# Layer 1's causal mask of the row maxima: from mask products on TensorE to additions on VectorE, with a new order of steps

## The edit

For r >= 2 the MXM steps are gone from TensorE's list, and MAX itself signals that its banks are filled. VectorE adds the mask in the accumulators, to the two diagonal blocks of both heads at once (128 x 512 elements, in place), waits for that addition, and then reduces as before. For r = 0 and 1 nothing of the computation changes. The lists of steps of all five queues are in a new order, in layer 0 too: the mask load comes before the first weights, `wo0` is split later, layer 1's MAX steps stand in pairs more often, and loads of layer 1's pieces are in another sequence. The diff, with the lists cut to layer 1's part of TensorE and VectorE and to the start of the DMA queue:

```diff
@@ ORDERS, "sp" @@
-        IDX:0 LUT XL:0 XL:1 LOAD:qk0 IDX:1 MASKS LOAD:qkv1 LOAD:v0 IDX:2 LOAD:wo0 IDX:3 STK:0:0 STK:0:1 STK:0:2 STK:0:3
-        NM:0:0 NM:0:1 STK:1:0 STK:1:1 STK:1:2 STK:1:3 LOAD:dn1_1 LOAD:dn1_0 NM:1:0 NM:1:1 LOAD:dn1_3
...
+        IDX:0 LUT XL:0 XL:1 MASKS LOAD:qk0 LOAD:v0 IDX:1 IDX:3 IDX:2 STK:0:0 STK:0:1 STK:0:2 LOAD:wo0 STK:0:3 LOAD:qkv1
+        NM:0:0 NM:0:1 STK:1:0 STK:1:1 STK:1:2 STK:1:3 LOAD:wo1 NM:1:0 NM:1:1 LOAD:dn1_0 LOAD:dn1_2 LOAD:dn1_3 LOAD:gu1_0
...
@@ ORDERS, "pe" @@
...
-        G:2:0 G:2:1 D:1:4 D:1:5 WARM:8 G:2:2 VR:2 G:2:3 G:2:4 CT:2 D:2:0 G:2:5 MAX:2:0 MXM:2:0 MAX:2:1 D:2:1 X:3
-        MXM:2:1 G:2:6 MAX:2:2 MXM:2:2 MAX:2:3 MXM:2:3 D:2:2 NM:2:0 QK:3 MAX:2:4 MXM:2:4 G:2:7 D:2:3 D:2:4 D:2:5
-        ST:2:0 MAX:2:5 MXM:2:5 G:2:8 MAX:2:6 MXM:2:6 G:2:9 ST:2:1 MAX:2:7 MXM:2:7 G:2:10 NM:2:1 PV:2:0 ST:2:2 ST:2:3
-        D:2:6 D:2:7 G:2:11 D:2:8 ST:2:4 ST:2:5 PV:2:1 G:2:12 D:2:9 ST:2:6 MAX:3:0 MXM:3:0 PV:2:2 MAX:3:1 ST:2:7
-        MXM:3:1 G:2:13 MAX:3:2 MAX:3:3 MXM:3:2 MXM:3:3 G:3:0 D:2:10 D:2:11 MAX:3:4 NM:3:0 PV:2:3 MXM:3:4 G:3:1 VR:3
-        G:3:2 ST:3:0 MAX:3:5 MXM:3:5 D:2:12 G:3:3 ST:3:1 CT:3 D:2:13 MAX:3:6 MAX:3:7 MXM:3:6 MXM:3:7 D:3:0 G:3:4
-        D:3:1 TR:2 NM:3:1 PV:3:0 ST:3:2 ST:3:3 D:3:2 G:3:5 G:3:6 ST:3:4 ST:3:5 PV:3:1 G:3:7 D:3:3 D:3:4 ST:3:6
-        ST:3:7 PV:3:2 G:3:8 G:3:9 D:3:5 D:3:6 D:3:7 G:3:10 G:3:11 OT:2 PV:3:3 D:3:8 G:3:12 D:3:9 TR:3 PROJ:2 OT:3
-        G:3:13 D:3:10 PROJ:3 D:3:11 D:3:12 D:3:13
...
+        OT:0 G:0:5 PV:1:2 D:1:2 D:1:3 PROJ:0 D:0:4 D:0:5 PV:1:3 TR:1 G:1:4 OT:1 G:1:5 X:2 PROJ:1 QK:2 G:2:0 WARM:8 D:1:4
+        D:1:5 G:2:1 G:2:2 VR:2 G:2:3 CT:2 G:2:4 D:2:0 MAX:2:0 MAX:2:1 D:2:1 G:2:5 MAX:2:2 MAX:2:3 G:2:6 X:3 D:2:2 NM:2:0
+        MAX:2:4 QK:3 D:2:3 G:2:7 ST:2:0 D:2:4 ST:2:1 MAX:2:5 G:2:8 MAX:2:6 D:2:5 ST:2:2 PV:2:0 MAX:2:7 ST:2:3 D:2:6
+        G:2:9 NM:2:1 D:2:7 G:2:10 G:2:11 ST:2:4 ST:2:5 PV:2:1 G:2:12 D:2:8 ST:2:6 ST:2:7 G:2:13 MAX:3:0 MAX:3:1 PV:2:2
+        D:2:9 D:2:10 D:2:11 MAX:3:2 MAX:3:3 PV:2:3 G:3:0 VR:3 G:3:1 NM:3:0 G:3:2 D:2:12 CT:3 D:2:13 MAX:3:4 MAX:3:5
+        G:3:3 G:3:4 MAX:3:6 ST:3:0 D:3:0 D:3:1 D:3:2 MAX:3:7 ST:3:1 G:3:5 G:3:6 ST:3:2 ST:3:3 D:3:3 G:3:7 NM:3:1 G:3:8
+        D:3:4 D:3:5 TR:2 G:3:9 ST:3:4 ST:3:5 PV:3:0 G:3:10 G:3:11 PV:3:1 ST:3:6 ST:3:7 PV:3:2 G:3:12 OT:2 PV:3:3 D:3:6
+        D:3:7 TR:3 D:3:8 D:3:9 PROJ:2 OT:3 G:3:13 D:3:10 D:3:11 PROJ:3 D:3:12 D:3:13
...
@@ ORDERS, "dve" @@
...
-        MAX:2:0 MAX:2:1 X:3 MAX:2:2 MAX:2:3 H:2:3 G:2:5 H:2:4 G:2:6 H:2:5 MAX:2:4 QK:3 H:2:6 ROT:3 G:2:7 MAX:2:5
-        G:2:8 MAX:2:6 MAX:2:7 H:2:7 G:2:9 ROTLO:3 H:2:8 G:2:10 H:2:9 G:2:11 MAX:3:0 H:2:10 MAX:3:1 H:2:11 G:2:12
-        MAX:3:2 MAX:3:3 H:2:12 G:2:13 MAX:3:4 G:3:0 H:2:13 G:3:1 LT:3 MAX:3:5 YF:2 G:3:2 MAX:3:6 G:3:3 MAX:3:7 G:3:4
-        TR:2 H:3:3 G:3:5 H:3:4 G:3:6 H:3:5 H:3:6 G:3:7 G:3:8 H:3:7 G:3:9 H:3:8 G:3:10 H:3:9 H:3:10 G:3:11 OT:2
-        G:3:12 H:3:11 TR:3 YA:2 OT:3 H:3:12 G:3:13 YA:3 H:3:13 YF:3
...
+        YF:1 G:2:0 YA:1 G:2:1 LNS:3 ROTLO:2 LT:2 G:2:2 G:2:3 G:2:4 LNN:3 MAX:2:0 MAX:2:1 MAX:2:2 MAX:2:3 X:3 H:2:3 H:2:4
+        MAX:2:4 G:2:5 G:2:6 QK:3 H:2:5 H:2:6 ROT:3 MAX:2:5 MAX:2:6 G:2:7 MAX:2:7 H:2:7 G:2:8 G:2:9 ROTLO:3 H:2:8 H:2:9
+        G:2:10 G:2:11 H:2:10 H:2:11 G:2:12 MAX:3:0 MAX:3:1 G:2:13 MAX:3:2 MAX:3:3 H:2:12 G:3:0 LT:3 H:2:13 G:3:1 G:3:2
+        YF:2 MAX:3:4 MAX:3:5 G:3:3 MAX:3:6 G:3:4 MAX:3:7 H:3:3 H:3:4 G:3:5 G:3:6 H:3:5 H:3:6 G:3:7 G:3:8 H:3:7 TR:2
+        G:3:9 H:3:8 G:3:10 H:3:9 OT:2 TR:3 G:3:11 H:3:10 H:3:11 YA:2 OT:3 G:3:12 G:3:13 H:3:12 H:3:13 YA:3 YF:3
...
@@ -197,7 +191,7 @@
 def filled_by(s):
 
     kind, r, j = s
-    if kind == "MAX":
+    if kind == "MAX" and r < B:
         return ("MXM", r, j)
     if kind == "ST" and r < B:
         return ("STM", r, j)
@@ -221,6 +215,7 @@
 
 
 CHUNK_LO_NTH = {e: order_of(e, "WLO") for e in ("dve", "pool")}
+MAX1_NTH = order_of("dve", "MAX", lambda s: s[1] >= B)
 MAX_HALF_NTH = order_of("dve", "MAX", lambda s: s[2] % HALF == HALF - 1)
 HI_NTH = {e: order_of(e, "HI") for e in ("act", "pool")}
 LO_NTH = {e: order_of(e, "LO") for e in ("dve", "pool")}
@@ -368,6 +363,7 @@
         neg_half_set, table_loaded = sem("neg_half_set"), sem("table_loaded")
         masks_loaded, const_loaded, ones_set = sem("masks_loaded"), sem("const_loaded"), sem("ones_set")
         comb_cleared, mxt_cleared, mx_done = sem("comb_cleared"), sem("mxt_cleared"), sem("mx_done")
+        max_masked = sem("max_masked")
         comb_in_dram, comb_spread = sem("comb_in_dram"), [sem(f"comb_spread{n}") for n in range(3)]
         idx_loaded = [sem(f"idx_loaded{n}") for n in range(N_CHUNKS)]
         diff_done, bits_done = sem("diff_done"), sem("bits_done")
@@ -613,9 +609,11 @@
                     for blk, at, keys in ((1, P, S), (0, 0, P)):
                         for r2 in range(2):
                             rows = slice(64 * r2, 64 * r2 + 48)
-                            pe.matmul(banks(s)[:, r2, at:at + keys],
+                            mm = pe.matmul(banks(s)[:, r2, at:at + keys],
                                       stk[rows, 0, j, blk * P:(blk + 1) * P], stk[rows, 1, j, 0:keys],
-                                      start=blk == 1, stop=False, skip_group_check=True)
+                                      start=blk == 1, stop=r >= B, skip_group_check=True)
+                    if r >= B:
+                        mm.then_inc(unit_ready, 1)
                 elif kind == "MXM":
 
                     if r == 0 and j == 0:
@@ -957,6 +955,13 @@
                     unit_filled(dve, s)
                     at = 2 * HALF * (j // HALF)
                     heads = slice(at + j % HALF, at + 2 * HALF, HALF)
+                    if r >= B:
+
+
+                        diag = banks(s)[:, :, 0:3 * P].rearrange("p r (a c) -> p r a c", c=P)[:, :, 0:3:2, :]
+                        dve.tensor_tensor(diag, diag, maskb[:, 0:1, :].unsqueeze(1).broadcast_to([P, 2, 2, P]), ALU.add)\
+                            .then_inc(max_masked, 1)
+                        dve.wait_ge(max_masked, MAX1_NTH[r, j] + 1)
                     dve.tensor_reduce(mx3[:, heads, :], banks(s)[:, :, 0:3 * P].rearrange("p r (a c) -> p r a c", c=P),
                                       AX.X, ALU.max).then_inc(read_out(s), 1)
                     if j % HALF == HALF - 1:
```

More of the change, by code:

```diff
@@ L116 @@
-        OUT:3
+        IDX:0 LUT XL:0 XL:1 MASKS LOAD:qk0 LOAD:v0 IDX:1 IDX:3 IDX:2 STK:0:0 STK:0:1 STK:0:2 LOAD:wo0 STK:0:3 LOAD:qkv1
+        NM:0:0 NM:0:1 STK:1:0 STK:1:1 STK:1:2 STK:1:3 LOAD:wo1 NM:1:0 NM:1:1 LOAD:dn1_0 LOAD:dn1_2 LOAD:dn1_3 LOAD:gu1_0
+        ROPE LOAD:gu1_4 LOAD:gu1_6 LOAD:gu1_3 LOAD:gu1_1 LOAD:dn1_4 LOAD:dn1_1 LOAD:gu1_5 LOAD:dn1_5 LOAD:gu1_2
+        LOAD:dn1_6 STK:2:0 KEEP:2 STK:2:1 SPREAD:2:0 STK:2:2 STK:2:3 NM:2:0 SPREAD:2:1 SPREAD:2:2 NM:2:1 STK:3:0 STK:3:1
+        STK:3:2 STK:3:3 NM:3:0 KEEP:3 SPREAD:3:0 SPREAD:3:1 SPREAD:3:2 NM:3:1 OUT:2 OUT:3
@@ L117 @@
     """,
     "pe": """
[L119 to L123, removed]
@@ L124 @@
-        V:1 D:0:2 MAX:1:6 MAX:1:7 MXM:1:6 MXM:1:7 G:1:2 ST:1:0 STM:1:0 NM:1:1 D:0:3 ST:1:1 ST:1:2 STM:1:1 STM:1:2
-        G:1:3 TR:0 ST:1:3 PV:1:0 STM:1:3 OT:0 D:1:0 PV:1:1 ST:1:4 ST:1:5 STM:1:4 STM:1:5 G:0:4 D:1:1 G:0:5 PV:1:2
-        ST:1:6 ST:1:7 STM:1:6 STM:1:7 D:1:2 D:1:3 PROJ:0 D:0:4 D:0:5 PV:1:3 TR:1 G:1:4 OT:1 G:1:5 X:2 PROJ:1 QK:2
-        G:2:0 G:2:1 D:1:4 D:1:5 WARM:8 G:2:2 VR:2 G:2:3 G:2:4 CT:2 D:2:0 G:2:5 MAX:2:0 MXM:2:0 MAX:2:1 D:2:1 X:3
-        MXM:2:1 G:2:6 MAX:2:2 MXM:2:2 MAX:2:3 MXM:2:3 D:2:2 NM:2:0 QK:3 MAX:2:4 MXM:2:4 G:2:7 D:2:3 D:2:4 D:2:5
@@ L134 @@
-        ST:3:7 PV:3:2 G:3:8 G:3:9 D:3:5 D:3:6 D:3:7 G:3:10 G:3:11 OT:2 PV:3:3 D:3:8 G:3:12 D:3:9 TR:3 PROJ:2 OT:3
-        G:3:13 D:3:10 PROJ:3 D:3:11 D:3:12 D:3:13
+        WARM:13 WARM:6 WARM:5 WARM:7 X:0 WARM:2 WARM:4 QK:0 X:1 V:0 MAX:0:0 WARM:10 MXM:0:0 MAX:0:1 MXM:0:1 WARM:3 G:0:0
+        G:0:1 MAX:0:2 MXM:0:2 MAX:0:3 MAX:0:4 MXM:0:3 MXM:0:4 MAX:0:5 MXM:0:5 MAX:0:6 MXM:0:6 MAX:0:7 MXM:0:7 WARM:0
+        NM:0:0 NM:0:1 QK:1 WARM:11 ST:0:0 D:0:0 STM:0:0 ST:0:1 STM:0:1 ST:0:2 STM:0:2 ST:0:3 STM:0:3 PV:0:0 ST:0:4
@@ new lines @@
+        ST:0:5 STM:0:4 STM:0:5 PV:0:1 ST:0:6 ST:0:7 STM:0:6 STM:0:7 PV:0:2 MAX:1:0 MXM:1:0 MAX:1:1 MXM:1:1 PV:0:3
+        MAX:1:2 MXM:1:2 MAX:1:3 MXM:1:3 G:0:2 V:1 NM:1:0 G:0:3 MAX:1:4 MAX:1:5 MXM:1:4 MXM:1:5 G:1:0 D:0:1 MAX:1:6
+        MAX:1:7 MXM:1:6 MXM:1:7 G:1:1 G:1:2 NM:1:1 ST:1:0 ST:1:1 STM:1:0 STM:1:1 D:0:2 D:0:3 ST:1:2 ST:1:3 STM:1:2
+        STM:1:3 G:1:3 TR:0 PV:1:0 ST:1:4 STM:1:4 D:1:0 ST:1:5 STM:1:5 D:1:1 ST:1:6 ST:1:7 PV:1:1 STM:1:6 STM:1:7 G:0:4
+        OT:0 G:0:5 PV:1:2 D:1:2 D:1:3 PROJ:0 D:0:4 D:0:5 PV:1:3 TR:1 G:1:4 OT:1 G:1:5 X:2 PROJ:1 QK:2 G:2:0 WARM:8 D:1:4
@@ L136 @@
+        D:3:4 D:3:5 TR:2 G:3:9 ST:3:4 ST:3:5 PV:3:0 G:3:10 G:3:11 PV:3:1 ST:3:6 ST:3:7 PV:3:2 G:3:12 OT:2 PV:3:3 D:3:6
+        D:3:7 TR:3 D:3:8 D:3:9 PROJ:2 OT:3 G:3:13 D:3:10 D:3:11 PROJ:3 D:3:12 D:3:13
     """,
     "act": """
```

(19 more changed lines are left out.)

24 lines of the change are left out of this document (12 added, 12 removed).

## The computation

```python
# S = 256 tokens, 256 channels, 16 heads of 16
scores = jnp.einsum('bhqd,bhkd->bhqk', q, k) / math.sqrt(HD)
causal = jnp.triu(jnp.ones((S, S), bool), k=1)
scores = jnp.where(causal, -jnp.inf, scores)
attn = jax.nn.softmax(scores, axis=-1)
out = jnp.einsum('bhqk,bhkd->bhqd', attn, v)
...
x = x + _L0_attn_ref(xn, ...) + _L0_ffn_ref(xn, ...)
xn = _layernorm(x, axis=-1)
x = x + _L1_attn_ref(xn, ...) + _L1_ffn_ref(xn, ...)
```

## Baseline

| | us |
|---|---|
| median of 3 runs | 217.16 (216.42 to 228.0) |
| the profiled execution, its own time | 216.43 |
| its span, slowest core (5) | 214.7 |
| spans of the 8 cores | 211.8 to 214.7 |

### Its profile

The page is one execution under the profiler, slowest core; times in us unless marked ns, Lnnn a source line. Parts: engine busy times, 40 slices in busy tenths (PEclk is TensorE's granted clock), DMA queues, the critical chain, the costliest instruction groups (busy, mean ns, idle before and its releaser), DMA issues.

```text
span 214.7 us, 4496 instructions; the slowest of 8 cores (211.8 to 214.7 us)
## 1 busy us (share of the span) xinstructions
PE 185.2 (86%) x1670; PEld 160.8 (75%) x1670; DVE 156.9 (73%) x285; ACT 128.7 (60%) x222; POOL 95.8 (45%) x98
## 2 busy tenths in 40 slices
...
GB/s 129 172 355 22 83 97 104 15 6 68 105 98 27 102 2 50 62 320 297 258 0 10 90 180 108 112 0 30 150 108 16 76 12 108 109 0 3 0 49 49
DMA packets 10744, 19.22 MB, mean 89 GB/s; under 512 B 2372, under 2 KB 4068, under 8 KB 10724
## 3 DMA queue, kind: packets, MB, share of 16 engines
...
## 4 chain that ended last, share of the span: by engine, by line
PE 47%; DVE 20%; issue 6%; SPq 5%; DMA 3%; ACT 1%; DVEq 0%
DVE mx L960 6%; PE gu L566 5%; DVE values L861 5%; PE gu L568 5%; PE gu L567 5%; SPq L485 4%; PE pv L667 4%; PE acc L566 3%; PE acc L567 3%; PE acc L568 3%; DMA stk<-split 3%; PE paira L641 2%; PE pairb L641 2%; DVE th L1002 2%; PE pv L670 2%
## 5 line engine op out<-in xcount | busy, mean ns | idle before, releaser
L861 DVE COPY_PREDICATED values<-bits,values 128x1024 f32<-128x1024 uint16 (+1 forms) x28 | 39.0, 1421 | 0.7
L566 PE MATMUL gu<-xT,wG 128*128 128x256 f32 x112 | 32.9, 294 | 0.4 <-DVE hb L1009 0.4
L568 PE MATMUL gu<-xT,wG 128*128 128x256 f32 x112 | 31.6, 282 | 0.0
L567 PE MATMUL gu<-xT,wG 128*128 128x256 f32 x112 | 31.6, 282 | 0.0
L1045 POOL TENSOR_TENSOR hs<-hb,hs 128x256 fp32r<-128x256 f32 (+1 forms) x18 | 16.5, 918 | 31.3 <-ACT hs L837 31.3
L828 ACT ACTIVATE th<-gu 128x256 f32<-128x256 f32 (+1 forms) x40 | 15.3, 383 | 20.4 <-PE gu L568 20.3
L1073 POOL TENSOR_TENSOR hb<-hb,combB 128x256 f32<-128x256 f32 x22 | 16.5, 755 | 22.9 <-DVE hb L1009 19.0
L837 ACT CAST hs<-hb 128x256 fp32r<-128x256 f32 (+1 forms) x40 | 16.0, 408 | 17.8 <-POOL hb L1073 12.3
L1002 DVE SCALAR_TENSOR_TENSOR th<-th,gu 128x256 f32<-128x256 f32 (+1 forms) x40 | 16.5, 413 | 10.8 <-ACT th L828 10.8
L566 PEld LDWEIGHTS gu<-xT,wG 128*128 128x128 f32 x112 | 21.1, 188 | 1.5 <-DVE hb L1009 1.0
L1032 POOL TENSOR_TENSOR wA<-values,wA 128x1024 fp32r<-128x1024 f32 (+1 forms) x3 | 7.4, 2455 | 32.3 <-ACT wA L770 31.4
(11 more groups left out here) (199 smaller groups left out, 546.8 us busy)
## 6 DMA issues: line engine op xcount, KB each, us to landing
...
```

Source lines behind the costliest of these rows:

```text
L566: pe.matmul(out, lhs(0), rhs(0), start=start, stop=False, **more)
L567: pe.matmul(out, lhs(0), rhs(1), start=False, stop=False, **more)
L568: return pe.matmul(out, lhs(1), rhs(0), start=False, stop=stop, **more)
L861: dve.copy_predicated(value_of(r, kept), bit_of(r, bit), value_of(r, other)).then_inc(select_done, 1)
```

## Forecast, written ahead of the run

Layer 1 was taken as bound by TensorE: 4 us less from the removed mask products, 2.5 us back for VectorE's additions, and zero for layer 0's reordering gave 215.6 us, between 211.5 and 220.0 us.

## Measured

Run time went up by 6.5%.

The changed kernel took 231.04 us (median of 4 runs, 230.18 to 234.07) against 216.79 us before in the same call: a ratio of 1.0655, with a 95% interval of 1.0594 to 1.0716. It is 6.6% slower, 14 us. Median times are over all runs, but ratios, and means and medians over the 8 cores, leave out slow runs, at most one in each set, in which the cores of a die ran at a lower clock than the others or the time was over 1.5% above the fastest.

The account below looks back on a forecast made before the run.

Parts of the forecast that it names:

- removes no work: Layer 0, where tables are decoded: the reordering was counted as zero, with an uncertainty of 2 us either way.
- VectorE's load: Layer 1, 120 to 180 us: 16 mask additions of 0.68 to 0.69 us, VectorE then busy about 53 of 60 us.
- two thirds of the gain given back, 2.5 us: Layer 1: banks held longer and gate products waiting for VectorE return 2.5 us of the 4 us gained.
- 16 x 0.8: Layer 1: 16 additions on VectorE, each with about 0.1 us of wait, put at 12.5 us in all.
- the strongest to the other side: Layer 1, 125 to 180 us: VectorE becomes the limit, gate tiles come late, 221.8 us; slower had chance 0.16.
- TensorE's gain: Layer 1: 32 mask products removed from TensorE, at most 5.4 us back, counted as 3 to 5 us.
- busy 56.80 of 60 us: Layer 1, 120 to 180 us: TensorE bounds it, so shortening its queue shortens the kernel if VectorE answers in time.
- Pairs of maxima: Layer 1: maxima in pairs between gate and down tiles should hide part of the waits for VectorE; no separate size.

## Afterwards

### Why the time came out higher than predicted

The prediction was 215.6 us, most likely within 2% of before; the kernel took 231.04 us against 216.79 us (ratio 1.0655, 1.0594 to 1.0716).

**The main cause is the new order of the steps in layer 0.** With the old lists of steps put back up to where layer 1 begins (early loads and conversions of layer 1's weights among them), and all else of the change kept, the kernel took 223.19 us: 7.9 of the 14 us are gone. The new order throughout, with the masks still made by products, took 230.13 us, nearly all of the loss without one addition. The prediction set this term to zero, plus or minus 2 us, since the reordering of layer 0 "removes no work". This is the step that failed. No work was added either, but each engine takes its list in order, and a step whose input is late holds all that is behind it. Three places are known:

- In the first part, up to about 57 us (decoding of the tables and first row maxima): 3.4 us, measured by putting that part back alone (227.62 us). In the changed kernel the second sequence's first maxima were at 64.3 us instead of 59.1 us. From 40 to 50 us TensorE's granted clock was 0.54 to 0.77 on its eight cores, against 0.83 to 1.00 before and with the old layer 0. On the slowest core TensorE had waited 1.83 and 1.60 us for VectorE's maxima just before the clock fell. VectorE's new list has three table selections, 3.73 us, between the first two row maxima, where the old one has three maxima in a row; the eighth began at 44.38 us instead of 40.79 us. That this is the way the 3.4 us arise is read from the traces, not isolated.
- ScalarE stood 1.95 us at a weight piece that was still in transfer, with ready work behind it. With that one step three places later the slowest core was faster by 2.0 us (231.04 to 229.05 us), and by 1.6 us on top of the first part (227.62 to 226.02 us). The intervals overlap both times, and the mean span of all cores fell by 1.0 us and by nothing. So this is worth some 2 us at most, and is not clear of noise.
- From 226.02 to 223.19 us no experiment separates anything. The traces show 2.3 us in layer 1, where four of VectorE's operations took 4.77 us beside GpSimd's subtractions of two weight pieces, and 2.47 us where the old layer 0 had already got the first of these pieces done. This is read, not isolated.

**VectorE's load: its size close, its price wrong.** The additions took 0.69 us each, as the similar operations had indicated, and VectorE was busy for 51.25 of the 60 us from 120 to 180 us, against 53 forecast. The step "two thirds of the gain given back, 2.5 us" missed. (The sum behind it is 16 x 0.8 = 12.8 us and not 12.5 us, which changes nothing; measured, an addition with its wait was 0.72 us, 11.5 us in all.) In the old order the additions alone made the kernel 224.91 us (ratio 1.0373, 1.0305 to 1.0441), so they cost 8.4 us net and, with the 1 us that the products' removal brings, about 9 us for 11.5 us of work. Idle time counted over 60 us is not idle time at the moment when the banks are waited for: VectorE was idle for 14.5 of these 60 us in that kernel, and TensorE still waited 6.7 us for maxima, 0.9 us before. Its clock was lower too, 0.91 to 0.97 on the eight cores where it had been 1.00; how much of the 8.4 us is the clock's is not known. The way named as the strongest to the other side, VectorE as the limit and 221.8 us, had this mechanism, with a smaller price than the additions had by themselves and without the larger cause. In the new order the same move costs about half a per cent (1.0595 with products, 1.0655 with additions, overlapping intervals). The costs of the two parts do not add. That the additions fall into waits which the new order makes anyway would explain it, but no run shows it.

**TensorE's gain: 3 to 5 us counted, 1 us had.** With the mask of layer 1's row maxima left out altogether in the old order the kernel took 216.25 us, ratio 0.9956 (0.9931 to 0.9981). That TensorE was busy 56.80 of 60 us was right, and taken as proof that all removed work shortens the kernel. But it was not limited by its own queue alone: with 32 products fewer its waits from 118 to 178 us rose from 2.4 to 3.6 us on the eight cores to 4.0 to 5.6 us. On the slowest core the clock fell as well (0.84 and 0.82 for 20 us); on the other seven it stayed at 1.00, and their spans were no shorter to speak of (211.4 to 214.1 us, against 211.8 to 214.7 us for the eight cores before). So the waits took the gain, and not the clock. In the old order the change's idea could not win more than 1 us, whatever VectorE did; how much the products' removal is worth in another order was not measured.

**Pairs of maxima: right in direction.** With additions, layer 1 in the new order and layer 0 in the old had a ratio of 1.0287, against 1.0373 in the old order throughout. Those intervals overlap, but the median core was 1.2 us or more shorter in every run. The pairs themselves were not isolated. The new layer 1 and the additions together still cost 2.9%, 6.2 us.

**Layer 1's own order, read from the traces.** In every kernel with layer 1's new order the first row maxima stood 13 to 16 us behind the second sequence's statistics, against 9 us in the old order. In VectorE's timelines of the changed kernel and of the kernel before, 13.7 and 8.9 us, the 4.8 us between them add up. Two operations ran beside a GpSimd subtraction that they had missed before, 2.33 instead of 1.19 us and 1.21 instead of 0.36 us. VectorE waited 2.6 instead of 0.5 us in all, now for the tanh of gate tiles that came late behind TensorE's wait of 3.3 us for the routing weights. The first addition with its wait is the last 0.7 us. No run isolates these. Moving the router's steps shortened TensorE's wait by 2 us and left the time as it was (224.04 against 223.19 us), with other operations of VectorE then lengthened beside GpSimd's.

**Open.** Of layer 0's 7.9 us only the first part's 3.4 us is clear of noise as a piece of its own. The share of the lower clock in the losses was not isolated: its mean over all cores was 0.911 in the changed kernel, 0.963 with the old layer 0 and 0.978 before.
